# First x chunks loaded among the query weights, up maps loaded four at a time, last block's even rows loaded later

## The chip, the cores and the metric

The kernel runs on all 8 cores of one Trainium2 chip. Each core computes one of the eight sequences of the batch and talks to no other core. The metric is the device time of the slowest core in microseconds (us).

Five engines work side by side on a core, each through its own list of instructions: TensorE (PE, with PEld for its weight loads), VectorE (DVE), ScalarE (ACT), GpSimd (POOL) and SyncE (SP). In this kernel nearly all transfers are issued by SP, one after the other, and a wait of SP holds back every issue behind it. Engines wait for each other by semaphores only.

## The reference

A transformer layer with the normalisation after each half:

```python
q = x @ Wq.T                       # 8 heads of 256
kv = x @ Wkv_down.T                # rank 64
k = kv @ Wk_up.T;  v = kv @ Wv_up.T
attn = softmax(q k^T / 16);  out = (attn v) @ Wo.T
x = layernorm(x + out)
# feed-forward, with a low rank part made of 16 tokens of x itself (tokens 1 to 16)
even, odd = lt[:, ::2], lt[:, 1::2]
m1, m2 = products of even and odd rows, reshaped to the weights' shapes
h = gelu(x @ W1.T + scale * (x . m1));  y = h @ W2.T + scale * (h . m2)
x = layernorm(x + y)
```

x is 8 x 2048 x 1024 float32, the hidden size 4096. Each core has 2048 tokens of 1024 values.

## The kernel before

Large products are done by splitting each operand into a large and a small part that TensorE multiplies at its fast rate; `split_...` functions make these parts, the large one on ACT, the small one on DVE. Some small products (the maps below) run as plain float32 and are recorded as two matmuls each.

**Preparation.** `a_map` (L622) folds the key up map into the query weights: 8 steps `i`, each of four float32 matmuls over four 128-row chunks `fc` of `wq`, into `Pa` or `Pb`. Steps 2p and 2p+1 use chunks 4p to 4p+3. DVE copies the result out (`a_copy`, L888), PE turns it (`a_turn`, L633), ACT and DVE split it into `A1` and `A2` (L1218, L894). Then, for each of four blocks of 512 tokens, PE computes the latent keys and values (`Pe`, L660 and L661, 16 matmuls) and four groups of queries (`Pa` to `Pd`, L674 and L675, 16 matmuls each) from x, of which ACT and DVE make `xA` and `xB` in chunks of 1024 columns (`split_x`, L1228 and L909), four chunks for a block. The keys' matmuls wait for each chunk (`v_xb`).

SP's order in the preparation: the down map `wkvf` (L383), chunk 0 of `wq` (L385), then, once DVE has zeroed `wkup`, 16 loads of 32 KB of the key up map (L389), then chunks 1 to 15 of `wq` (L393), of which 8 to 11 wait for `a_map` step 1 and 12 to 15 for step 3, three small parameters, then x in chunks (L403). `xf` has three buffers, so x chunk 3 is issued when DVE has split chunk 0 (`v_xb`).

**Attention.** 256 units: four blocks of 512 queries (64 units a block), in each 8 heads, in each 8 pairs of key chunks. In a unit PE makes the scores (`psS`, L718), ACT the exponential (`xr`, L1334), ACT or DVE its large part `eA` (L1338 or L1055, by a shared planner, `share_eA`, which adds up what each engine has to do in a unit, `extra_work`), DVE the small part `eB` (L1057), and PE the weighted sums (`psU`, L730 and L731), one unit behind. Beside them further work hangs on unit numbers r within a block. In block 0 it is the output map `b_map` (L745): 32 float32 matmuls on the units of `BMAP`, with the value up map `wvup` as stationary operand; POOL zeroes `wvup` once the first scores are made (L1503), and SP then issues 16 loads of 32 KB (L512). `BTILE` and `WOLOAD` are the units of its evictions and of the weight reloads. In later blocks it is the output projection (`y_map`), residual and normalisation of the block before.

**Block 3** has more. On unit r = 8 and 9 DVE copies 16 transposed columns of the normalised tokens out of PSUM and scales them (`spread_even`, L1024 and L1026), SP writes them to DRAM at r = 11 (`store_even`, L491 and L494, eight DMAs) and at r = 13 loads four of the even rows back, each spread over 128 partitions (`load_even1`, L503, four loads of 128 KB); ACT reads them first at r = 60 (`outer_w1`). In the same stretch SP stores the normalised block 1 (`store_z1`, L445, r = 9 and 12), loads x of block 2 for the residual (`load_xqb`, L439, r = 12 and 14; the half at 14 waits until all of block 1 has landed in DRAM), and loads the normalised tokens back for the feed-forward (`load_z`, L478, r = 15 and 18, ...), which ACT and DVE split (`split_z`, L1301 and L1032) at r = 19, 22, ... in between units.

After the attention the feed-forward runs two blocks of 1024 tokens (L836 and L852).

Of the kernel before, what the change touches and what calls it, by code (L numbers as in the profile page):

```python
# [58 lines left out]

BMAP = {3 + m * 57 // 32: m for m in range(32)}  # L60
BTILE = {3 + (4 * i + 3) * 57 // 32 + 1: i for i in range(8)}
WOLOAD = {3 + (2 * fc - fc % 4 - 4) * 57 // 32 + 1: fc for fc in range(4, 16)}

# [6 lines left out]
def extra_work(u):  # L70

    qi, r = divmod(u, 64)
    act = vec = 0
    if u >= 8 and r % 8 == 2:
        act += 1
    if u >= 16 and r % 16 == 9:
        vec += 1
    if u in SPLIT_AT:
        act += 1
        vec += 1  # L80
    if qi == 0 and r in BTILE:
        act += 1
        vec += 1
    vec += len(NORM.get(u, ()))
    if qi == NQB - 1:
        if r in ZSPLIT:
            act += 1.7
            vec += 1.8
        if r in (8, 9):
            vec += 1.8  # L90
        if r in (60, 62):
            act += 2.1
        if r in (61, 62):
            vec += 1
    i = PIECE.get(u - 1)
    if i is not None and i < 16 and i % 2 == 1:
        vec += 1
    i = PIECE.get(u + 2)
    if i is not None and i >= 16 and i % 2 == 1:
        act += 1  # L100
    return act, vec
# [80 lines left out]
def build_nc():  # L182
# [199 lines left out]
    def sync_program(e):  # L382
# [3 lines left out]
        e.wait_ge(v_zero, 1)  # L386
        for fc in range(16):
            o = fc * 128 + 64 * ((fc // 2) % 2)
            e.dma_start(out=wkup[:, o:o + 64], in_=wku[fc * 128:(fc + 1) * 128, :]).then_inc(s_wku, 16)  # L389
        for fc in range(1, 16):  # L390
            if fc >= 8:
                e.wait_ge(pe_A, 2 * ((fc - 8) // 4) + 2)
            e.dma_start(out=wqs[:, (fc % 8) * D:(fc % 8 + 1) * D],  # L393
                        in_=wq[fc * 128:(fc + 1) * 128, :]).then_inc(s_wq[fc % 8], 16)
# [3 lines left out]
                                               ap=[[0, 128], [1, 1]])).then_inc(s_par, 16)  # L398

        def load_x(n):  # L400
            tb, cp = divmod(n, 4)
            ge(e, v_xb, n - 2)
            e.dma_start(out=xf[:, (n % 3) * 1024:(n % 3 + 1) * 1024].rearrange("p (c t) -> p c t", c=2),  # L403
                        in_=xT[cp * 256:(cp + 1) * 256, tb * QBS:(tb + 1) * QBS].rearrange(
                            "(c p) t -> p c t", p=128)).then_inc(s_xf[n % 3], 16)

# [8 lines left out]

        for n in range(7):
            load_x(n)
# [91 lines left out]
        e.wait_ge(g_wv, 1)  # L509
        for fc in range(16):  # L510
            o = fc * 128 + 64 * ((fc // 2) % 2)
            e.dma_start(out=wvup[:, o:o + 64], in_=wvu[fc * 128:(fc + 1) * 128, :]).then_inc(s_wvu, 16)  # L512
        load_xqb(0, 0)
        load_xqb(0, 1)
        for u in range(NU):
# [14 lines left out]
            if qi == NQB - 1:  # L530
                if r in ZLOAD:
                    load_z(0, ZLOAD[r])
                if r == 11:
                    store_even()
                if r == 13:
                    for i in range(4):
                        load_even1(2 * i)
                if r == 57:
# [74 lines left out]
    def tensor_program(e):  # L613
# [21 lines left out]

        e.wait_ge(s_wku, 256)
        e.wait_ge(g_idn, 2)
# [96 lines left out]
        def b_map(m):  # L734
# [4 lines left out]
            if m == 0:  # L739
                e.wait_ge(s_wvu, 256)  # L740
            if j == 0:
# [118 lines left out]
    def vector_program(e):  # L860
# [37 lines left out]

        for i in range(9):
            if i < 8:  # L900
                a_copy(i)
            if i > 0:
                a_second(i - 1)

        def split_x(n):
# [4 lines left out]
                                   xf[:, (n % 3) * 1024:(n % 3 + 1) * 1024],  # L910
                                   op0=ALU.mult, op1=ALU.add).then_inc(v_xb)

        def q_second(n):
# [13 lines left out]

        for n in range(4):
            split_x(n)
        for tb in range(NQB):  # L930
# [116 lines left out]
        for u in range(NU):  # L1047
# [19 lines left out]
            if qi == NQB - 1:  # L1067
                if r in (8, 9):
                    spread_even(r - 8)
                if r in ZSPLIT:  # L1070
# [138 lines left out]
    def scalar_program(e):  # L1209
        wkv3 = wkvf[:].rearrange("p (c l) -> p c l", l=LR)  # L1210
        e.wait_ge(s_wkv, 16)
        for k in range(2):
            e.activation(out=wkvA[:].rearrange("p (c l) -> p c l", l=128)[:, :, 64 * k:64 * k + 64], in_=wkv3,
                         func=AF.Copy, scale=CS - 1.0).then_inc(a_wkv)
        for i in range(8):
            p, half = divmod(i, 2)
            e.wait_ge(pe_at, i + 1)
            e.activation(out=A1[:].rearrange("p (c m) -> p c m", m=512)[:, 4 * half:4 * half + 4,  # L1218
                                                                        p * 128:(p + 1) * 128],
                         in_=P[2 + i % 2][:].rearrange("p (c m) -> p c m", m=128),  # L1220
                         func=AF.Copy, scale=(CS - 1.0) / 16.0).then_inc(a_A1)

        def split_x(n):
# [6 lines left out]

        for n in range(4):
            split_x(n)
        for tb in range(NQB):
# [48 lines left out]
        def square(q, d):  # L1282
            e.wait_ge(v_r1, DC * q + d + 1)
            ge(e, pe_ss, DC * q + d - 1)
            e.activation(out=sqs[:, (d % 2) * 512:(d % 2 + 1) * 512], in_=xqb[:, d * 512:(d + 1) * 512],
                         func=AF.Square).then_inc(a_sq)
# [263 lines left out]
```

## Time and profile before

| | us |
|---|---|
| median of 3 runs | 1782.24 (1782.03 to 1783.78) |
| the profiled execution | 1783.19 |
| its span on the slowest core, core 6 | 1781.6 |
| spans of the eight cores | 1768.4 to 1781.6 |

| engine, core 6 | busy us | share of the span |
|---|---|---|
| PE | 1665.4 | 93% |
| PEld | 1201.7 | 67% |
| DVE | 1187.6 | 67% |
| ACT | 1148.9 | 64% |
| POOL | 2.5 | 0% |

Times in the views are microseconds from the span's start on core 6 unless another core is named. "SPq" is the time in which SP issues a transfer; the transfer itself lands later. In brackets at the end of a timeline's row stands how long the engine sat idle before it and what released it. PEclk is the granted TensorE clock as a share of full speed (2.4 GHz; the other level is 1.2).

### The profile page before, as it was taken

The page shows a single profiled execution, that of the slowest core. Times are in us where ns is not written, and L with a number is a line of the kernel's source. Part 1 is how long each engine was busy: PE and PEld are TensorE (multiplying, and loading weights), DVE is VectorE, ACT ScalarE, POOL GpSimd, SP SyncE. Part 2 cuts the span into 40 slices and gives each one's busy share as a digit, 9 for nine tenths or more (in the row PEclk, how much of TensorE's full clock was granted, in tenths as well). Part 3 has the DMA queues.
Part 4 walks back from the last instruction along what each step waited for, and adds up shares of the span by engine and source line. Part 5 has one row for each costly group of instructions (what it writes and reads, how often), then busy time and mean ns, then how long its engine had stood idle before and what let it go on. Part 6 is the DMA issues. An engine that isn't in the chain of part 4 may idle for free.

```text
span 1781.6 us, 23205 instructions; the slowest of 8 cores (1768.4 to 1781.6 us)
## 1 busy us (share of the span) xinstructions
PE 1665.4 (93%) x6672; PEld 1201.7 (67%) x6672; DVE 1187.6 (67%) x1396; ACT 1148.9 (64%) x1991; POOL 2.5 (0%) x7
## 2 busy tenths in 40 slices
PE   6897999998998897899999999999999999999993
PEld 2674554664754554677888888875778888888862
DVE  2575889889889787366655675583765567556545
ACT  1564789889888687475665566674676557655441
POOL 0000000000000000000000000000000000000000
PEclk9898999999999998999999999999999999999997
DMA  7434320001202314332322332251243333322102
GB/s 211 150 107 130 103 70 22 16 19 57 70 22 67 113 39 149 99 116 62 119 87 87 90 113 93 74 181 42 80 149 93 90 90 112 101 84 87 36 30 95
DMA packets 83045, 158.21 MB, mean 89 GB/s; under 512 B 19412, under 2 KB 27620, under 8 KB 82920
## 3 DMA queue, kind: packets, MB, share of 16 engines
q1 hardware_dynamic: 78312, 148.33, 27.6%
q10 hardware_dynamic: 4608, 8.39, 1.4%
q8 instruction: 57, 0.93, 0.2%
q14 instruction: 68, 0.56, 0.1%
HBM read 131.36 MB, written 16.88 MB: 83 GB/s over the span
## 4 chain that ended last, share of the span: by engine, by line
PE 82%; ACT 5%; DVE 4%; issue 4%; DMA 3%; SPq 2%; ACTq 0%; DVEq 0%
PE psOa L852 13%; PE psOb L852 13%; PE psHa L836 12%; PE psHb L836 12%; PE psSa L718 3%; PE psUa L730 3%; PE psSb L718 3%; PE psUa L731 3%; PE psUb L730 2%; PE psUb L731 2%; PE psYb L773 2%; PE psYa L769 2%; PE psHb L811 2%; PE psHa L809 2%; ACT xr L1334 1%
## 5 line engine op out<-in xcount | busy, mean ns | idle before, releaser
L1057 DVE SCALAR_TENSOR_TENSOR eB<-eA,xr 128x1024 fp32r<-128x1024 f32 x256 | 310.4, 1223 | 45.9 <-ACT eA L1338 24.3
L836 PE MATMUL psHb<-zt,w1m 128*128 128x512 f32 x1024 | 245.8, 397 | 5.6 <-DVE sqf L1133 3.2
L836 PE MATMUL psHa<-zt,w1m 128*128 128x512 f32 x1024 | 245.8, 397 | 0.4 <-DVE r L1139 0.2
L1106 DVE SCALAR_TENSOR_TENSOR ht<-ht,hf 128x1024 fp32r<-128x1024 f32 x64 | 78.4, 1225 | 234.7 <-ACT ht L1405 234.7
L836 PEld LDWEIGHTS psHb<-zt,w1m 128*128 128x128 f32 x1024 | 193.4, 189 | 53.7 <-issue 8.0
L836 PEld LDWEIGHTS psHa<-zt,w1m 128*128 128x128 f32 x1024 | 193.9, 190 | 47.7 <-issue 1.5
L1311 ACT ACTIVATE w1t<-evb,z1cols 128x128 f32<-128x128 f32 x512 | 162.9, 389 | 15.1 <-DVE w1f L1040 14.9
L1378 ACT ACTIVATE hf<-evb,z1cols 128x128 f32<-128x128 f32 x500 | 158.6, 388 | 20.7 <-DVE ht L1106 20.7
L1334 ACT ACTIVATE xr<-psSa,Ub 128x1024 f32<-128x1024 f32 x128 | 143.5, 1121 | 41.2 <-PE psSa L718 38.9
L852 PE MATMUL psOa<-ht,w2A 128*128 128x512 f32 x512 | 162.8, 400 | 1.9 <-DVE r L1118 1.9
L1387 ACT ACTIVATE w2A<-w2f 128x512 fp32r<-128x512 f32 x128 | 80.6, 629 | 129.3 <-DVE w2f L1096 129.3
L852 PE MATMUL psOb<-ht,w2A 128*128 128x512 f32 x512 | 162.6, 399 | 0.0
L852 PE MATMUL psOa<-ht,w2B 128*128 128x512 f32 x512 | 161.1, 397 | 0.0
L852 PE MATMUL psOb<-ht,w2B 128*128 128x512 f32 x512 | 160.2, 395 | 0.0
L1334 ACT ACTIVATE xr<-psSb,Ub 128x1024 f32<-128x1024 f32 x128 | 143.4, 1120 | 22.5 <-PE psSb L718 16.1
L1101 DVE SCALAR_TENSOR_TENSOR w2B<-w2f,w2A 128x512 fp32r<-128x512 f32 x128 | 88.3, 690 | 81.3 <-ACT w2A L1387 81.3
L730 PE MATMUL psUb<-eA,VTA 128*65 128x512 f32 x256 | 103.5, 404 | 12.1 <-DVE eB L1057 12.0
L852 PEld LDWEIGHTS psOa<-ht,w2A 128*128 128x128 f32 x512 | 97.0, 190 | 26.0 <-issue 4.3
L852 PEld LDWEIGHTS psOb<-ht,w2A 128*128 128x128 f32 x512 | 96.5, 189 | 24.3 <-issue 2.9
L852 PEld LDWEIGHTS psOa<-ht,w2B 128*128 128x128 f32 x512 | 97.1, 190 | 22.2
L852 PEld LDWEIGHTS psOb<-ht,w2B 128*128 128x128 f32 x512 | 96.5, 188 | 21.9
L730 PE MATMUL psUa<-eA,VTA 128*65 128x512 f32 x256 | 103.0, 402 | 2.8 <-DVE eB L1057 2.8
(188 smaller groups left out, 2577.1 us busy)
## 6 DMA issues: line engine op xcount, KB each, us to landing
w1f<-w1p SPq DMA_DIRECT2D x64, 512.0 KB, 4.1
w2f<-w2p SPq DMA_DIRECT2D x128, 256.0 KB, 2.8
wqs<-wq SPq DMA_DIRECT2D x16, 512.0 KB, 7.6
xf<-xT SPq DMA_DIRECT2D x16, 512.0 KB, 5.0
wos<-woT SPq DMA_DIRECT2D x16, 512.0 KB, 4.0
xqb<-xT SPq DMA_DIRECT2D x32, 256.0 KB, 5.0
z1d<-xqb SPq DMA_DIRECT2D x32, 256.0 KB, 5.2
zt<-z1d SPq DMA_DIRECT2D x16, 512.0 KB, 4.8
```

The source lines that it names most:

```text
L718: mm = e.matmul(psS[u % 2][:, j * 512:(j + 1) * 512], ks[:, kc * 128:(kc + 1) * 128], QS[:, h * T + qi * QBS:h * T + (qi + 1) * QBS], star ...
L730: e.matmul(psU[hq % 2][:], VTA[:, vs], eA[:, es_], start=(kp == 0 and j == 0), stop=False)
L731: mm = e.matmul(psU[hq % 2][:], VTB[:, vs], eB[:, es_], start=False, stop=(kp == 7 and j == 1))
L836: mm = e.matmul(half_(h_bank(k), half), w, half_(z_(c, second), half), start=(c == 0 and second == 0), stop=(c == DC - 1 and second == 1))
L852: mm = e.matmul(half_(psO[s], half), w[:, ws], half_(h_(slot, second), half), start=(q == 0 and second == 0), stop=(q == 3 and second == 1))
L1057: e.scalar_tensor_tensor(eB[:, ss], eA[:, ss], -(CS - 1.0), xr[:, ss], op0=ALU.mult, op1=ALU.add).then_inc(v_eb)
L1101: e.scalar_tensor_tensor(w2B[:, ws], w2f[:, ws], CS, w2A[:, ws], op0=ALU.mult, op1=ALU.subtract).then_inc(v_w2)
L1106: e.scalar_tensor_tensor(h_(n % 8, 1), h_(n % 8, 0), -(CS - 1.0), hf[:], op0=ALU.mult, op1=ALU.add).then_inc(v_h)
L1311: op = e.activation(out=w1t[:, c * 128:(c + 1) * 128], in_=evb1[:, b * 128:(b + 1) * 128], func=AF.Copy, scale=z1cols[:, o:o + 1])
L1334: e.activation(out=xr[:, ss], in_=psS[u % 2][:], func=AF.Exp, bias=Ub[:, col:col + 1], scale=1.0).then_inc(a_x)
L1378: op = e.activation(out=even_tmp(m)[:, q * 128:(q + 1) * 128], in_=evb[:, i * 256 + o:i * 256 + o + 128], func=AF.Copy, scale=z1cols[:, b ...
L1387: e.activation(out=w2A[:, ws], in_=w2f[:, ws], func=AF.Copy, scale=CS - 1.0).then_inc(a_w2)
```

## The change

- The 16 loads of each up map (`wku`, `wvu`; 32 KB each) become 4 loads of 128 KB. The rows of 256 bytes stay as they are.
- x chunks 0, 1 and 2 are issued ahead of query weight chunks 6, 7 and 8. ACT splits the first four x chunks after its `a_map` steps 4 to 7, DVE in its steps 5 to 8, in place of after all of them.
- The output map's units in block 0 start at 6, not 3, and are spread by 54/32 of a unit, not 57/32; evictions and reloads follow.
- In block 3 `spread_even` moves from r = 8 and 9 to 9 and 11, `store_even` from 11 to 16, and the four `load_even1` from 13 to 36, 38, 40 and 42. `square` of block 2 gets a wait for the stores, since it writes the tile that they read. The planner's entries follow.

```diff
-BMAP = {3 + m * 57 // 32: m for m in range(32)}
-BTILE = {3 + (4 * i + 3) * 57 // 32 + 1: i for i in range(8)}
-WOLOAD = {3 + (2 * fc - fc % 4 - 4) * 57 // 32 + 1: fc for fc in range(4, 16)}
+BMAP = {6 + m * 54 // 32: m for m in range(32)}
+BTILE = {6 + (4 * i + 3) * 54 // 32 + 1: i for i in range(8)}
+WOLOAD = {6 + (2 * fc - fc % 4 - 4) * 54 // 32 + 1: fc for fc in range(4, 16)}
...
-        if r in (8, 9):
-            vec += 1.8
+        if r in (9, 11):
+            vec += 2.1
...
-        for fc in range(16):
-            o = fc * 128 + 64 * ((fc // 2) % 2)
-            e.dma_start(out=wkup[:, o:o + 64], in_=wku[fc * 128:(fc + 1) * 128, :]).then_inc(s_wku, 16)
+        def load_up(out, w, g, s):
+            o = g * 128 + 64 * (g // 2)
+            e.dma_start(out=out[:].rearrange("p (a r) -> p a r", r=512)[:, :, o:o + 64],
+                        in_=w.rearrange("(a b p) l -> b p a l", b=4, p=128)[g]).then_inc(s, 16)
...
+        for g in range(4):
+            load_up(wkup, wku, g, s_wku)
         for fc in range(1, 16):
+            if fc in (6, 7, 8):
+                load_x(fc - 6)
             if fc >= 8:
                 e.wait_ge(pe_A, 2 * ((fc - 8) // 4) + 2)
...
-        for n in range(7):
+        for n in range(3, 7):
             load_x(n)
...
-        for fc in range(16):
-            o = fc * 128 + 64 * ((fc // 2) % 2)
-            e.dma_start(out=wvup[:, o:o + 64], in_=wvu[fc * 128:(fc + 1) * 128, :]).then_inc(s_wvu, 16)
+        for g in range(4):
+            load_up(wvup, wvu, g, s_wvu)
...
-                if r == 11:
+                if r == 16:
                     store_even()
-                if r == 13:
-                    for i in range(4):
-                        load_even1(2 * i)
+                if r in (36, 38, 40, 42):
+                    load_even1(r - 36)
...
         for i in range(9):
             if i < 8:
                 a_copy(i)
             if i > 0:
                 a_second(i - 1)
+            if i >= 5:
+                split_x(i - 5)
...
-                if r in (8, 9):
-                    spread_even(r - 8)
+                if r in (9, 11):
+                    spread_even((r - 9) // 2)
...
+            if i >= 4:
+                split_x(i - 4)
...
+            if q == NQB - 2 and d == 0:
+                e.wait_ge(s_evd, 128)
```

## Rows read from the trace of the kernel before

**Rows 1.** Windows: stretch, length, busy us of each engine (instructions), PEclk, DMA share, GB/s.

```profile
20.00:50.00 30.00, 30.00 (x88) 14.17 (x86) 9.06 (x14) 3.58 (x6) 0.00 (x0) 1.00 0.75 253
...
55.00:63.00 8.00, 5.49 (x14) 3.78 (x14) 2.95 (x3) 1.08 (x2) 0.00 (x0) 0.68 0.61 197
...
287.00:411.00 124.00, 121.36 (x483) 75.53 (x481) 112.60 (x124) 109.21 (x118) 0.00 (x0) 1.00 0.07 18
```

**Rows 2.** Timeline of PE, preparation: start, us, engine, line, operation, operands, count, [idle before].

```profile
13.57 2.04 PE L622 MATMUL Pa<-wqs,wkup 128*128 128x512 f32 x2 [13.57 <-DMA wkup<-wku]
...
22.68 3.60 PE L622 MATMUL Pb<-wqs,wkup 128*128 128x512 f32 x8
...
50.86 0.63 PE L633 MATMUL Pd<-idn,ATs 128*128 128x128 f32 x4 [0.68 <-DVE ATs L888]
54.60 0.76 PE L660 MATMUL Pe<-xA,wkvA 128*128 128x512 f32 x1 [3.11 <-DVE xB L909]
...
63.64 0.63 PE L674 MATMUL Pa<-xA,A 128*128 128x512 f32 x1
...
68.37 0.39 PE L674 MATMUL Pa<-xA,A 128*128 128x512 f32 x1
68.59 0.39 PE L675 MATMUL Pa<-xB,A 128*128 128x512 f32 x1
```

**Rows 3.** Timeline of SP, preparation: the issues of the up map and query weights.

```profile
3.41 7.45 SPq L389 DMA_DIRECT2D wkup<-wku  x16
10.90 24.95 SPq L393 DMA_DIRECT2D wqs<-wq  x15
```

**Rows 4.** DMA issues from 1 to 14 us: count, KB each, us from issue to landing.

```profile
wkup<-wku SPq DMA_DIRECT2D x16, 32.0 KB, 2.5
wkvf<-wkvT SPq DMA_DIRECT2D x1, 256.0 KB, 3.1
```

**Rows 5.** Timelines of ACT and DVE, preparation: the splits of A and x.

```profile
60.04 1.06 ACT L1228 ACTIVATE xA<-xf 128x1024 fp32r<-128x1024 f32 x1 [5.02 <-DMA xf<-xT]
...
52.29 0.69 DVE L894 SCALAR_TENSOR_TENSOR A<-Pd,A 128x512 fp32r<-128x512 f32 x1 [0.62 <-ACT A L1218]
...
61.20 1.23 DVE L909 SCALAR_TENSOR_TENSOR xB<-xA,xf 128x1024 fp32r<-128x1024 f32 x1 [4.47 <-ACT xA L1228]
```

**Rows 6.** Timeline of all engines, first units of the attention.

```profile
153.74 7.95 SPq L512 DMA_DIRECT2D wvup<-wvu  x16
...
160.28 1.12 ACT L1334 ACTIVATE xr<-psSb,Ub 128x1024 f32<-128x1024 f32 x1 [0.56 <-PE psSb L718]
...
164.98 1.17 PE L745 MATMUL psYa<-wos,wvup 128*128 128x512 f32 x2 [3.92 <-DMA wvup<-wvu]
...
172.55 1.12 ACT L1334 ACTIVATE xr<-psSa,Ub 128x1024 f32<-128x1024 f32 x1
```

**Rows 7.** Timelines of SP and ACT, block 3; last row: a wait of SP's there.

```profile
567.07 2.56 SPq L491 DMA_DIRECT2D evd<-sqs  x4
...
571.08 2.16 SPq L439 DMA_DIRECT2D xqb<-xT  x4
...
576.56 2.36 SPq L503 DMA_DIRECT2D evb<-ev1d  x4
583.13 1.75 SPq L439 DMA_DIRECT2D xqb<-xT  x4
585.06 1.16 SPq L478 DMA_DIRECT2D zt<-z1d  x2
...
593.14 1.06 ACT L1301 ACTIVATE zt<-zt 128x1024 fp32r<-128x1024 f32 x1 [8.08 <-DMA zt<-z1d]
...
SPq L489 <- DVE sqs L1026: 3.4, 1, 3.4
```

**Rows 8.** Waits on core 4, 140 to 175 and 560 to 600: us, times, longest.

```profile
PE psYa L745 <- DMA wvup<-wvu: 2.7, 1, 2.7
...
ACT zt L1301 <- DMA zt<-z1d: 6.2, 1, 6.2
```

More of the change, by code:

```diff
@@ L386, in sync_program, with load_x @@
         e.wait_ge(v_zero, 1)
-        for fc in range(16):
-            o = fc * 128 + 64 * ((fc // 2) % 2)
-            e.dma_start(out=wkup[:, o:o + 64], in_=wku[fc * 128:(fc + 1) * 128, :]).then_inc(s_wku, 16)
+        def load_up(out, w, g, s):
+            o = g * 128 + 64 * (g // 2)
+            e.dma_start(out=out[:].rearrange("p (a r) -> p a r", r=512)[:, :, o:o + 64],
+                        in_=w.rearrange("(a b p) l -> b p a l", b=4, p=128)[g]).then_inc(s, 16)
+        def load_x(n):
+            tb, cp = divmod(n, 4)
+            ge(e, v_xb, n - 2)
+            e.dma_start(out=xf[:, (n % 3) * 1024:(n % 3 + 1) * 1024].rearrange("p (c t) -> p c t", c=2),
+                        in_=xT[cp * 256:(cp + 1) * 256, tb * QBS:(tb + 1) * QBS].rearrange(
+                            "(c p) t -> p c t", p=128)).then_inc(s_xf[n % 3], 16)
+        for g in range(4):
+            load_up(wkup, wku, g, s_wku)
         for fc in range(1, 16):
+            if fc in (6, 7, 8):
+                load_x(fc - 6)
             if fc >= 8:
@@ L398, in sync_program @@
                                                ap=[[0, 128], [1, 1]])).then_inc(s_par, 16)
[L400 to L405, printed above, removed]
         def move_q2(n):
@@ L634, in a_turn @@
             mm.then_inc(pe_at)
-        e.wait_ge(s_wku, 256)
+        e.wait_ge(s_wku, 64)
         e.wait_ge(g_idn, 2)
@@ L739, in b_map @@
             if m == 0:
-                e.wait_ge(s_wvu, 256)
+                e.wait_ge(s_wvu, 64)
             if j == 0:
@@ L897, in a_second @@
                                    op0=ALU.mult, op1=ALU.subtract).then_inc(v_A2)
[L899 to L903, printed above, removed]
         def split_x(n):
@@ L911, in split_x @@
                                    op0=ALU.mult, op1=ALU.add).then_inc(v_xb)
+        for i in range(9):
+            if i < 8:
+                a_copy(i)
+            if i > 0:
+                a_second(i - 1)
+            if i >= 5:
+                split_x(i - 5)
         def q_second(n):
@@ L926, in q_max @@
             e.reduce_max(qpm[:, n:n + 1], P[6 + norm_index(n) % 2][0:2, :], axis=AX.X).then_inc(v_nm)
-        for n in range(4):
-            split_x(n)
         for tb in range(NQB):
@@ L1214, in scalar_program, with split_x @@
                          func=AF.Copy, scale=CS - 1.0).then_inc(a_wkv)
+        def split_x(n):
+            tb, cp = divmod(n, 4)
+            o = (tb % 2) * DC * 512 + cp * 1024
+            e.wait_ge(s_xf[n % 3], 16 * (n // 3 + 1))
+            ge(e, pe_q, 4 * (tb - 1))
+            e.activation(out=xA[:, o:o + 1024], in_=xf[:, (n % 3) * 1024:(n % 3 + 1) * 1024],
+                         func=AF.Copy, scale=1.0 / CS).then_inc(a_xa)
         for i in range(8):
@@ L1221, in scalar_program @@
                          func=AF.Copy, scale=(CS - 1.0) / 16.0).then_inc(a_A1)
-        def split_x(n):
-            tb, cp = divmod(n, 4)
-            o = (tb % 2) * DC * 512 + cp * 1024
-            e.wait_ge(s_xf[n % 3], 16 * (n // 3 + 1))
-            ge(e, pe_q, 4 * (tb - 1))
-            e.activation(out=xA[:, o:o + 1024], in_=xf[:, (n % 3) * 1024:(n % 3 + 1) * 1024],
-                         func=AF.Copy, scale=1.0 / CS).then_inc(a_xa)
-        for n in range(4):
-            split_x(n)
+            if i >= 4:
+                split_x(i - 4)
         for tb in range(NQB):
```

## The prediction, written before the change was run

> **What bounds the kernel now.** TensorE is busy 93% of the span, but a share over stages says little, so I read the stages one by one: first the windows (which engine is full, which clock is granted), then the timeline of each place where PE is not full, then SP's timeline there, since all transfers go through SP. The middle of the attention and the feed-forward keep PE full: block 1 has 121.36 us of PE in 124 us, at full clock [rows 1]. The change touches none of that. It touches three places where PE waits for something that SP issued late.
>
> First, the preparation. PE begins at 13.57, when the key up map lands [rows 2], because SP issues that map in 16 pieces over 7.45 us and the next query chunk only at 10.90 [rows 3]. From 22.68 the map steps run back to back, 3.43 us each and full of PE (the last row's 3.60 less the overlap at its end), until PE has turned the last one at 50.86 + 0.63 = 51.49. Then it waits 3.11 us for the first x split, and within the keys again, because x chunk 3 has not landed: ACT waits 5.02 us for it and DVE 4.47 us for ACT [rows 2, 5]. After that idle time the clock is granted at 0.68 from 55 to 63, that is partly at 1.2 GHz [rows 1], and the first query group starts at 63.64 and ends at 68.98, 5.3 us for 16 matmuls that start 0.22 to 0.23 us apart once the clock is back [rows 2].
>
> Second, unit 3 of the attention: PE stands 3.92 us for the value up map, again issued in 16 pieces over 7.95 us [rows 6]. Third, unit 19 of block 3: ACT stands 8.08 us for the first `load_z`, which SP issues only at 585.06 [rows 7].
>
> **Up maps in four loads, key side.** One issue takes 7.45/16 = 0.47 us, so twelve fewer put query chunk 1 at 5.3 in place of 10.90: 5.6 us earlier. When a 128 KB load lands the trace does not show: 32 KB took 2.5 us and 256 KB in the same 256-byte rows 3.1 us [rows 4]. I take the upper, so with the last issue at 3.41 + 3 x 0.47 = 4.8 the map lands at 7.9, 5.7 us earlier than 13.57. The first step runs at the low clock and waits for its chunks in both cases (the first two records take 2.04 us, against 0.43 each later [rows 2]), so the whole of the map steps shifts by the chunks' 5.6. A burst of 2,048 small rows ahead of the chunks might cost 1.6 of it, and nothing above 6.0 is to be had: **term A1 5.6, bounds 4.0 to 6.0**.
>
> **x among the query weights.** x chunks are as large as weight chunks, 512 KB, and from 20 to 50 the DMA engines moved 253 GB/s at a share of 0.75, which is 337 GB/s while busy, or 1.55 us a chunk [rows 1]. Seven transfers from 5.3, with 3.1 us to land, put weight chunk 6 at 19.3; steps come 3.87 us apart (a step and a turn of 0.44), so step 2 needs it at about 22.7. Chunk 7 comes at 22.4, needed at 23.5. Chunks 8 to 11 wait for step 1 (20.5), queue behind x chunk 2 (24.0) and end at 30.2, needed at 31.3. So the margin is about 1 us, and I cost this at nothing; the price if it fails is a rival below. On ACT and DVE the four splits add 4 x 1.06 and 4 x 1.23 us [rows 5] to engines that are busy 3.58 and 9.06 us of 30 [rows 1]: hidden, except for the end. SP's x chunk 3 now follows the first DVE split (step 5 ends at 20.5 + 4 x 3.87 = 36.0, copy, split of A and split of x take it to about 39.5), and lands some 5 us later [rows 5], ahead of its use.
>
> **The end of the map steps.** On the clock of before: PE is done turning at 51.49 and starts the keys at once. From 50.9 DVE has two splits of A (0.69) and the last two of x (1.23) to do [rows 5], 3.84 us and four hand-overs of 0.1, so until 55.2; the keys' 13th matmul would want the last one at 51.49 + 12 x 0.23 = 54.25. PE waits 1.0. Keys and first queries are 32 matmuls of 0.23, 7.4 us; with the wait 8.4, so they end at 59.9 in place of 68.98. This **term A2 is 9.1**. It stands on the clock staying at 2.4 GHz across waits of 0.7 and 1.0 us, after 28 full microseconds. If it falls for all 32, they take 13.7 and A2 is 2.8; without the wait it is 10.1. Afterwards the order of the stage is that of before and PE is full, so nothing gives it back.
>
> **Value up map and output map.** Four issues end at 153.74 + 4 x 0.5 = 155.7; landing 3.1 us after (158.9), or behind the 2 MB of output weights issued just ahead (about 160), it is there before unit 6, at 162. From unit 5 (160.28) to unit 8 (172.55) are 12.27 us [rows 6]; three units of block 1's length (124/64 = 1.94 [rows 1]) are 5.8, so 6.4 us are lost. Two of the 32 maps that ran in that stretch now come later, into units where PE is nearly full, 0.86 us each: **term B 6.4 - 1.7 = 4.7**. On core 4 the wait is 2.7 [rows 8], which leaves 1.0 as the lower bound; 6.4 is the upper.
>
> **Even rows in block 3.** The load that ACT waits for stands behind the x half at 583.13, and that waited for the stores of block 1 to land. SP came to all this late: it waited 3.4 us for `spread_even`, then spent 567.07 to 571.08 on `store_even`; then the four `load_even1` (2.36 us of issue, beside the wait) put 0.5 MB into the queue in which the stores were still landing, 1.55 us at the rate above [rows 1, 7]. With them gone, the first x half can go 7.4 us earlier; the stores follow DVE's last normalised chunk, at least 4.0 us earlier, and land 1.55 sooner still. So the load moves up by 5.5 to 9 us, where ACT lacks 8.08. I take all of it, being nearer the upper end, since the first x half, 1 MB, is then out of the stores' way too: **term C 8.1, bounds 5.5 to 9**. Core 4's wait of 6.2 [rows 8] lies inside. What is moved costs: eight issues (4 us) at r = 16, behind the first `load_z` and ahead of the second, which is wanted only at r = 22; four loads between r = 36 and 42, 0.6 us each, behind the queue's own waits and 18 units ahead of their use; two `spread_even` of the same work, one unit or two later and still ahead of `y_map` at r = 13, which waits in any case for a later DVE result; the new wait in `square` at r = 30 is for stores issued 14 units before. The planner moves a few `eA` from one engine to the other. I cost these at nothing; if DVE's crowding at r = 9 shows, it is one 1.2 us instruction.
>
> **Sum.** 5.6 + 9.1 + 4.7 + 8.1 = 27.5 us. The profiled execution took 1783.19, so it would take 1755.7; it lies 0.95 above the median of 1782.24, so the median goes to 1754.7, say **1755**. Core 6 has the longest waits and loses most, but core 4, with 3.1 us less to win at B and C, starts from 1770.3, so the slowest core stays near this sum.
>
> **Rivals.** (1) *PE waits for weight chunks.* If the rate is below 337 GB/s with eight cores on the same weights, the three x chunks (4.65 us) come out of A1, and idle time pulls the clock down as it did at 54.60, so that A2 is 2.8: 1755 + 4.65 + 6.3 = 1766. Against it: by the rate of the row each weight chunk has about 1 us in hand. (2) *Block 3's stall moves.* The stores follow DVE, which is crowded at r = 9 to 11, and only half of C comes: 1759. (3) *The merged loads are bound by their 256-byte rows,* not by their issue, and land as late as 16 did: A1 and most of B gone, 1755 + 5.6 + 3.7 = 1764. Against it stands the 256 KB load that landed in 3.1 us [rows 4]. (4) *Slower:* the map steps lose the full clock. PE now starts on a thinner supply of weights; if the clock stays at the level of the first step, seven steps cost 3.43 us more each, 24.0, and A2 is 2.8, which adds 6.3: 1785. It needs the low clock in six or more of the eight steps to reach the time of before. For it: the clock was low through the first step, while PE waited for chunks. Against: from 20 to 50 it was granted in full [rows 1].
>
> On rivals 1 and 4 the Trainium skill bears, TensorE: Matmul & The Clock Gate, section HAM oscillation: where a batch of matmuls waits for its next slice of weights, the clock is halved for each batch that follows. By that rule an x chunk ahead of the weights is dear, and the sum would be rival 4's 1785 if every step had to wait. The trace agrees as far as it goes, with 0.68 granted after the wait of 3.11 us; whether a wait of 1 us does it, no row shows.
>
> **How the numbers follow.** Forecast 0.73, with its own range of 1749 to 1761; rival 1 0.08, rival 2 0.10, rival 3 0.05, rival 4 0.04. The upper bounds of all terms together give 1782.2 - 31.5 = 1751, and 2 us are left for the spread of the cores: 1749 below. Above, 1766 takes in rivals 1 to 3; the lower bounds together (13.3 us) would give 1769, which I leave out with rival 4. A change within 0.2% (3.6 us) cannot be told from none; it is 0.01, slower 0.04, faster 0.95.
>
> **What would show it.** Right: SP's query chunk 1 at about 5.3; the first map matmul at 8; keys that start within 0.2 us of the last turn and wait once, about 1 us; the first query group done near 54.3; full clock from 20 to 60; the attention's first unit some 14.7 us earlier; no wait of PE for `wvup`; no wait of ACT for `zt` at unit 19. Wrong: a wait of PE for `wqs` in steps 2 to 5, a low clock after 20, a wait of ACT for `zt` over 2 us, or block 0 longer than before less 5.

## The result, and the profile after

The changed kernel takes 1775.43 us (median of 20 executions, 1757.39 to 1951.39) beside 1783.67 us for the kernel before in the same comparison: ratio 0.9904, 95% interval 0.9881 to 0.9927. It is faster, as forecast, but by 8 us in the median where 27.5 were forecast, and the median lies above the range. In eleven of the 20 executions of the changed kernel two to six cores, in neighbouring pairs, were granted less clock than the rest, and those took 1775 us and more, while the nine in which all cores show a mean clock of about 0.98 took 1757.4 to 1765.6. The profiled execution (1790.37 us) is one of the eleven: on six of its cores the clock was 0.81 for long stretches. From its view of spans and mean granted clocks by core:

```profile
core 0: 1778.2 us, clock 0.966
...
core 2: 1745.2 us, clock 0.984
...
core 5: 1788.8 us, clock 0.949
```

Its windows from 706 to 868 us, core 0 and then core 2 (columns as in [rows 1]):

```profile
706.00:868.00 162.00, 158.10 (x563) 124.17 (x562) 79.58 (x97) 85.04 (x182) 0.00 (x0) 0.80 0.30 79
...
706.00:868.00 162.00, 160.28 (x664) 124.17 (x663) 93.36 (x114) 100.99 (x224) 0.00 (x0) 1.00 0.28 89
```

PE is as busy on both, 158 and 160 of 162 us, but at 0.80 it does 563 matmuls where core 2 does 664. No wait explains the missing 101 (the 0.80 is 0.81 for 155 us, with 6.8 us at 0.50 between). To see what the change does, a core must be read that was granted its clock throughout: cores 2 and 3 of this execution, or the whole kernel profiled again on other chips.

Core 2, timeline of PE in the preparation (answers [rows 2]):

```profile
9.75 2.05 PE L627 MATMUL Pa<-wqs,wkup 128*128 128x512 f32 x2 [9.75 <-DMA wkup<-wku]
...
18.63 3.60 PE L627 MATMUL Pb<-wqs,wkup 128*128 128x512 f32 x8
...
26.82 1.10 PE L627 MATMUL Pa<-wqs,wkup 128*128 128x512 f32 x2 [1.58 <-DMA wqs<-wq]
...
48.54 0.63 PE L638 MATMUL Pd<-idn,ATs 128*128 128x128 f32 x4 [0.68 <-DVE ATs L893]
48.93 0.48 PE L665 MATMUL Pe<-xA,wkvA 128*128 128x512 f32 x1
...
52.71 0.47 PE L665 MATMUL Pe<-xA,wkvA 128*128 128x512 f32 x1 [0.57 <-DVE xB L908]
53.02 0.40 PE L666 MATMUL Pe<-xB,wkvB 128*128 128x512 f32 x1
```

The map lands at 9.75 in place of 13.57, step 1 starts at 18.63 in place of 22.68, but the last turn comes at 48.54 against 50.86: of the 4 us won at the start half is gone, and the wait of 1.58 for a weight chunk is where. Keys start at once after the last turn, wait once, 0.57 us, and the matmuls stay at 0.4 us.

Its timeline of SP and the windows of two stretches (answer [rows 3, 7] and [rows 1]):

```profile
3.41 2.04 SPq L390 DMA_DIRECT2D wkup<-wku  x4
5.49 4.00 SPq L407 DMA_DIRECT2D wqs<-wq  x5
...
557.61 0.33 SPq L485 DMA_DIRECT2D zt<-z1d  x1
```

```profile
20.00:50.00 30.00, 27.74 (x91) 13.72 (x90) 12.53 (x17) 7.52 (x12) 0.00 (x0) 1.00 0.71 246
54.00:62.00 8.00, 8.00 (x38) 6.15 (x37) 4.98 (x7) 6.33 (x11) 0.00 (x0) 1.00 0.42 126
```

Query chunk 1 is issued at 5.49. From 54 to 62 the clock is full, where [rows 1] had 0.68. The first `load_z` goes out at 557.61 in place of 585.06; 19.7 us of that is that this core reaches unit 208 sooner (555.6 for 575.3), so within block 3 it goes 7.8 us earlier. And the two stalls of [rows 6, 7] are gone (timelines of ACT, PE and ACT again):

```profile
149.11 1.12 ACT L1341 ACTIVATE xr<-psSb,Ub 128x1024 f32<-128x1024 f32 x1 [0.79 <-PE psSb L723]
...
154.25 1.11 ACT L1341 ACTIVATE xr<-psSa,Ub 128x1024 f32<-128x1024 f32 x1
...
154.24 1.02 PE L750 MATMUL psYa<-wos,wvup 128*128 128x512 f32 x2
...
571.57 1.06 ACT L1308 ACTIVATE zt<-zt 128x1024 fp32r<-128x1024 f32 x1
```

Units 5 to 8 take 5.14 us (149.11 to 154.25) against 12.27; neither PE at its first `wvup` matmul nor ACT at its first `zt` has idle time before it.

Where the time went, by means over the eight cores: the profile of before against that of the whole change on another chip, where every core was granted 0.98 to 0.99 (run e13_whole_d below), read from each core's timelines:

| point | before | whole change | gained in between | forecast |
|---|---|---|---|---|
| last matmul of the map's last turn | 51.3 | 50.7 | 0.6 | A1 5.6 |
| unit 0 of the attention | 150.1 | 141.7 | 7.8 | A2 9.1 |
| unit 208 (block 3, unit 16) | 573.1 | 557.7 | 7.0 | B 4.7 |
| unit 255 | 689.3 | 664.4 | 9.5 | C 8.1 |
| end of the core | 1775.8 | 1756.4 | -5.5 | 0 |

The sum is 19.4 us, where 27.5 were forecast. Two lines are wrong by 5 us each: the first and the last. The two profiles are of different chips. On one and the same chip the mean of the eight cores fell by 21 us, on each of three chips (executions with every core at 0.974 or more: 1777.3 to 1756.2 beside e13_whole_d, and likewise beside e12_whole_c and e5_whole_b), so the last line may be 1 to 2 us too large. The experiments look for both, and for whether the 0.81 belongs to the change.

### The profile page after: what moved, and what is told of

It is laid out like the page before. It is cut to its first block, busy times and chain, and to the rows that moved or that the text cites. A ratio compares the mean times of both kernels' runs of the same rounds, so it can differ in the third digit from the quotient of the medians.

```text
span 1788.8 us, 23182 instructions; the slowest of 8 cores (1745.2 to 1788.8 us)
## 1 busy us (share of the span) xinstructions
PE 1691.6 (95%) x6672; PEld 1222.2 (68%) x6672; DVE 1190.0 (67%) x1395; ACT 1149.6 (64%) x1992; POOL 2.5 (0%) x7
## 4 chain that ended last, share of the span: by engine, by line
PE 84%; DVE 4%; ACT 4%; DMA 3%; issue 3%; SPq 1%; ACTq 0%; DVEq 0%
PE psOa L857 13%; PE psOb L857 13%; PE psHb L841 12%; PE psHa L841 12%; PE psSb L723 3%; PE psSa L723 3%; PE psUb L735 3%; PE psUa L735 3%; PE psUb L736 3%; PE psUa L736 3%; PE psYb L778 2%; PE psYa L774 2%; PE psHb L816 2%; PE psHa L814 2%; ACT xr L1341 1%
## 5 line engine op out<-in xcount | busy, mean ns | idle before, releaser
L841 PEld LDWEIGHTS psHa<-zt,w1m 128*128 128x128 f32 x1024 | 193.8, 189 | 48.4 <-issue 2.4
```

The costliest lines, as they stand in the source:

```text
L841: mm = e.matmul(half_(h_bank(k), half), w, half_(z_(c, second), half), start=(c == 0 and second == 0), stop=(c == DC - 1 and second == 1))
```

## Experiments

All runs are of one comparison each with the kernel before on the same chip; ratios are to it, with 95% intervals. Kernels of one chip stand together.

### The parts, alone and together

The edits are the hunks of the diff: e2 and e9 have the preparation only, e3 and e10 only the value up map and the output map's units, e4 and e11 only the even rows:

```diff
 e2, e9:   +for g in range(4): load_up(wkup, wku, g, s_wku)
           +if fc in (6, 7, 8): load_x(fc - 6)
           +if i >= 5: split_x(i - 5)      (ACT: i >= 4, i - 4)
 e3, e10:  +for g in range(4): load_up(wvup, wvu, g, s_wvu)
           +BMAP = {6 + m * 54 // 32: m for m in range(32)}
 e4, e11:  +if r == 16: store_even()
           +if r in (36, 38, 40, 42): load_even1(r - 36)
```

> The whole change again. Theory: the three stages gave what was forecast, and what is missing is a granted clock of 0.81 for some 160 us on one or two pairs of cores, which costs about 20 us of the slowest core. Then executions fall into two groups, one near 1758 to 1765 with all cores at 0.98, one near 1775 to 1785 with a pair at 0.965, and the kernel before on the same chip shows the second group seldom. Rival one: the 0.81 belongs to the chip at that time and not to the kernel; then the kernel before has it as often, near 1800. Rival two: the stages gave less; then no execution comes under 1765.

> The preparation's part alone (key up map in four loads, x chunks among the query weights, splits inside the map steps). Theory, from the cores of the changed kernel's trace that keep 0.98: the first unit comes 11 to 12 us earlier, so 1771 where no pair of cores falls to 0.81. Forecast as on record: 14.7, so 1768. If the preparation is what brings the 0.81 about, half of the executions show it here and few do in the two other parts alone.

> The output map's part alone (value up map in four loads, maps on units 6 to 58). Theory: the wait of PE for the value up map goes, 5 to 7 us, so 1776; forecast on record 4.7, so 1778. If block 0 gives more because maps and scores no longer meet at the start, 8 us. If this part brings the 0.81 clock about, half of the executions are 20 us over that.

> The even rows' part alone (stored at unit 16, loaded at 36 to 42, spread at 9 and 11). Theory: ACT's wait at unit 19 of block 3 goes, 8 to 10 us, so 1773; forecast on record 8.1, so 1775. Rival: the stall moves to another load, then 4 us. If this part brings the 0.81 clock about, half of the executions are 20 us over that.

Measured, beside 1818.55 us for the kernel before: the whole change 1798.78, the preparation 1812.83 (ratio 0.9944, 0.9902 to 0.9987), the value map 1813.8 (0.999, 0.9916 to 1.0064, inconclusive), the even rows 1812.08. The whole change gains 19.8 us. This chip grants less to every kernel; the spans and clocks of the profile with the preparation alone:

```profile
core 1: 1807.0 us, clock 0.946
...
core 4: 1775.6 us, clock 0.968
```

The kernel before shows 0.94 to 0.97 on every core here too. So a lower clock is granted without the change as well, and the share of each part can't be read on this chip. The same four kernels on another one:

> The preparation's part alone, a second time, in the hope of a chip that keeps 0.98. From the stages of the whole change: first unit 8 to 9 us earlier in the mean of the cores (150.1 to 142), so 9 us under the kernel before if nothing is given back; if cores that arrive in step at the turn to the feed-forward pay for it there (4 us longer from the last unit to the end in the whole change), 5. Forecast on record 14.7.

> The output map's part alone, a second time. From the stages: units 0 to 8 take 13.6 us in place of 18 to 24, units 8 to 64 as long as before, so 6 to 7 us under the kernel before. Forecast on record 4.7.

> The even rows' part alone, a second time. From the stages: units 208 to 216 of the attention take 19.5 us in place of 26, and units 216 to 255 take 88 in place of 90.5, so 8 to 9 us under the kernel before. Forecast on record 8.1.

> The whole change a third time beside its parts. If the parts add up, 22 to 26 us under the kernel before. For the granted clock of 0.81 on a pair of cores: theory, it strikes the kernel before about as often as this one on the same chip; rival, it strikes this one in half of its executions and the kernel before in a tenth, as in the first comparison.

Measured beside 1787.04: preparation 0.9963 (0.9944 to 0.9982), value map 0.996 (0.994 to 0.9979), even rows 0.9952 (0.9914 to 0.9989), the whole change 0.9887 (0.9853 to 0.992; median 1763.72). None of the four profiles shows 0.81. The parts add up to 1.3% and the whole gives 1.1%, the same within the intervals: no part undoes another. In their timelines the preparation brings unit 0 8.8 us forward (150.1 to 141.3), the value map shortens units 0 to 8 from 20.3 to 13.9, the even rows units 208 to 255 from 116.2 to 106.9. Each is 2 to 3 us longer than before from the first feed-forward matmul on (1083.4, 1084.3, 1084.5 against 1081.2).

### What the key side's terms are worth

e5 is the whole change again; e6 issues x chunks 0 to 2 just ahead of weight chunk 8, behind chunk 7; e7 puts the splits behind the map steps; e8 loads the key map in 16 pieces.

```diff
 e6:  -if fc in (6, 7, 8): load_x(fc - 6)
      +if fc == 8:
      +    for n in range(3): load_x(n)
 e7:  -    if i >= 5: split_x(i - 5)
      +for n in range(4): split_x(n)
 e8:  -for g in range(4): load_up(wkup, wku, g, s_wku)
      +for fc in range(16): e.dma_start(out=wkup[:, o:o + 64], ...)
```

> The whole change once more, for a second look at the clock. On the chip of the first comparison the kernel before fell to a granted 0.81 as well, at many places. Theory: the 0.81 belongs to places where a pair of cores draws most, it is there in every version, and how often it strikes differs from chip to chip; the gain is 20 to 24 us wherever before and after are struck alike. Rival: the change itself brings it; then here too the kernel before keeps 0.98 on all cores in executions where this one falls to 0.965 on a pair.

> The whole change with x chunks 0 to 2 issued behind query weight chunk 7, in place of ahead of 6, 7 and 8. Theory: the wait of PE for weight chunk 7 (1.6 to 2.8 us in the changed kernel) goes, and the keys start 1.6 to 2.8 us earlier; nothing else moves, so 2 us under the whole change. Rival: weight chunks 8 to 11 then wait behind three x chunks and step 4 stands for as long; then no difference.

> The whole change, but with the four splits of x behind the map steps again. Theory: the keys wait for the first split as before (3 us) and for x chunk 3, which is issued only after the first split (5 us), and the clock falls: the first query group is done 8 to 10 us later than with the whole change, the forecast's term A2 of 9.1. Rival for the clock: if full work of PE from 18 to 134 us without a break is what brings the 0.81 about, it is rarer here than in the whole change.

> The whole change with the key up map in 16 loads again; the value up map stays in four. Theory: the first map matmul comes at 13.6 in place of 9.8 to 10.3, all later ones with it, less what PE then no longer waits for weight chunk 7 (1.6 to 2.8): 1 to 2.5 us over the whole change. Forecast on record for this part: 5.6.

Measured beside 1789.79: e5 0.9863 (0.9839 to 0.9887), e6 0.9864 (0.9839 to 0.9888), e7 0.9898 (0.9869 to 0.9927), e8 0.9897 (0.9877 to 0.9917). With the splits last, core 0's timeline of PE and its window show the stall of before:

```profile
54.46 0.47 PE L665 MATMUL Pe<-xA,wkvA 128*128 128x512 f32 x1 [3.11 <-DVE xB L908]
```

```profile
54.00:62.00 8.00, 5.49 (x16) 4.04 (x17) 3.81 (x4) 1.93 (x2) 0.00 (x0) 0.77 0.59 196
```

It costs 8.4 us at unit 0 (150.7 against 142.3): term A2 stands. For A1, PE's timelines of core 0 in e8 and then in e6:

```profile
13.96 3.88 PE L628 MATMUL Pa<-wqs,wkup 128*128 128x512 f32 x4 [13.96 <-DMA wkup<-wku]
...
32.22 1.10 PE L628 MATMUL Pa<-wqs,wkup 128*128 128x512 f32 x2 [2.68 <-DMA wqs<-wq]
```

```profile
31.21 5.68 PE L628 MATMUL Pa<-wqs,wkup 128*128 128x512 f32 x8 [2.08 <-DMA wqs<-wq]
```

With the old map loads and x among the weights the last turn (its last matmul, as in the table) comes at 54.9 in the mean, 3.5 us later than in the kernel before, and 3.5 us later than in e5, the whole change on the same chip. With x behind chunk 7 the wait is not gone: it moves to chunk 8, from step 2 to step 4, and the last turn comes at 50.3, 1.1 us before that of e5. So the merge gives 3.5 us on this chip, and the x chunks cost about as much where they stand ahead of weights that are still wanted.

### The merge without x, and x behind later weights

e17 is the kernel before with only the key map merged. e18 is the whole change with the x chunks behind weight chunks 9, 11 and 12, whose issue waits for finished steps (and with the even rows late, as in e15 below).

```diff
 e17:  (before) +for g in range(4): load_up(wkup, wku, g, s_wku)
 e18:  -if fc in (6, 7, 8): load_x(fc - 6)
       +if fc in (9, 11, 12): load_x((9, 11, 12).index(fc))    (behind the load of wqs)
```

> The kernel before with one edit: the key up map in four loads. x chunks stay behind all weight chunks and the splits behind the map steps. Theory (the merge is worth about 5 us, and in the whole change the three x chunks ahead of the later weight chunks take 3.5 of it back in one slow map step): first map at 10.2 to 10.6, every map step after it 4.5 to 5.0 us earlier than before, no slow third step, last turn near 46.5 in the mean of the cores against 51.3; the keys still wait 3.4 us for the first split, so the first unit is 4 to 5 us earlier and the end 2 to 5 us. Rival (the weights come no faster than before, whatever is issued ahead): the later steps lose the gain without any x chunk, last turn at 50 to 51.

> The whole change with the even rows' loads at F1 k = 1, and the first three x chunks issued behind weight chunks 9, 11 and 12, which wait for finished map steps, in place of ahead of chunks 6, 7 and 8. Theory (what x costs is that it stands ahead of weights that PE is short of): steps 3 to 5 start 3 to 4 us earlier than in the whole change, last turn at 46.5 to 48.5 in place of 50.2 to 50.7, if the splits then keep up the first unit at 138 to 139, and the end at 1757 to 1760. Rival (the sum of the bytes ahead of the last weight chunk decides, not their order, as when they stood behind chunk 7): last turn at 50 again, or the splits hold ACT and DVE and the turns wait for them; end 1760 to 1763.

Measured beside 1785.75: e17 1782.08 (0.9958, 0.9926 to 0.9991), last turn at 46.7 in the mean, 4.6 us earlier than before. Core 0's PE, in the whole change (e13) and then in e17:

```profile
22.34 1.88 PE L627 MATMUL Pa<-wqs,wkup 128*128 128x512 f32 x4
25.25 1.10 PE L627 MATMUL Pa<-wqs,wkup 128*128 128x512 f32 x2 [1.03 <-DMA wqs<-wq]
28.28 2.05 PE L627 MATMUL Pa<-wqs,wkup 128*128 128x512 f32 x2 [1.93 <-DMA wqs<-wq]
...
30.97 5.19 PE L627 MATMUL Pb<-wqs,wkup 128*128 128x512 f32 x8
```

```profile
20.74 3.60 PE L627 MATMUL Pa<-wqs,wkup 128*128 128x512 f32 x8
...
24.61 3.60 PE L627 MATMUL Pb<-wqs,wkup 128*128 128x512 f32 x8
```

And their windows from 20 to 36 us, e13 first:

```profile
20.00:36.00 16.00, 13.05 (x30) 5.66 (x29) 2.77 (x4) 1.20 (x2) 0.00 (x0) 0.79 0.91 291
```

```profile
20.00:36.00 16.00, 16.00 (x52) 7.87 (x51) 5.53 (x8) 2.39 (x4) 0.00 (x0) 1.00 0.75 266
```

Without x ahead of it, step 2 runs in 3.60 us; with x it waits twice, the clock falls to 0.79 over the stretch, and the eight matmuls of the next step take 5.19 us. From 20 to 36 us PE issues 30 matmuls and not 52, although the DMA engines move more (291 against 266 GB/s): more arrives, but x is among it.

Core 0 is the worst of the eight. The wait is on all cores of e13, the fall of the clock on three of them (0, 3 and 4); core 6 waits as long, and its next step takes 3.60 us at a clock of 1.00:

```profile
23.61 1.10 PE L627 MATMUL Pa<-wqs,wkup 128*128 128x512 f32 x2 [1.43 <-DMA wqs<-wq]
26.23 1.10 PE L627 MATMUL Pa<-wqs,wkup 128*128 128x512 f32 x2 [1.53 <-DMA wqs<-wq]
...
27.60 3.60 PE L627 MATMUL Pb<-wqs,wkup 128*128 128x512 f32 x8
```

In the mean step 3 starts at 29.4 in e13 and at 26.1 in e17, and the last turn comes at 50.7 and 46.7. The splits of x, which e17 has later too, are not what does it: e7 has them last and its last turn at 51.9. That settles where A1 went: 4.0 us to the x chunks.

e18 gives 0.9858 (0.9779 to 0.9936), an interval too wide to rank it; its profiled execution, with all cores at 0.98, took 1754.22, the lowest of any profile here, and the three of its six executions with every core at 0.98 took 1754.2 to 1759.7. Steps 3 to 5 start 4.0 to 4.3 us earlier than in e13 (means), then a short wait returns in step 6, and the last turn comes at 48.4 (mean), unit 0 at 139.4 against 141.7. Its PE, core 0:

```profile
31.57 3.60 PE L628 MATMUL Pb<-wqs,wkup 128*128 128x512 f32 x8
...
37.12 1.10 PE L628 MATMUL Pa<-wqs,wkup 128*128 128x512 f32 x2 [0.65 <-DMA wqs<-wq]
```

### What is given back at the feed-forward

The idea: two cores of a pair that reach the turn from the attention to the feed-forward at about the same time load each other's transfers; before, stalls that differ from core to core kept them apart. e14 restores one such stall (the value map in 16 pieces, products at the old units); e15 moves four 128 KB loads out of the burst at the turn; e16 adds the order of e6 to that.

```diff
 e14:  -for g in range(4): load_up(wvup, wvu, g, s_wvu)   (and BMAP, BTILE, WOLOAD of before)
 e15:  -for i in range(4): load_even(0, i)                (ahead of the feed-forward's loop)
            load_w1(k + 3)
       +    if k == 1:
       +        for i in range(4): load_even(0, i)
```

> The whole change again, beside the three others. Theory (cores that reach the turn to the feed-forward together slow each other's transfers): 20 to 23 us under the kernel before, cores of a pair within 3 us of each other at unit 255, mean time from the first feed-forward matmul to the end 1084 to 1088 us against 1081 before. Rival (what is missing is all a lower granted clock on some pairs, nothing is given back at the turn): mean of that time 1081 as before wherever the clock is 0.98.

> The preparation and the last block's even rows as in the whole change, but the value up map in 16 loads and its products at the units of before: the stall at units 5 to 8, which differs from core to core, is back. Theory (spread of the cores): the first units lose 7 us on the whole, the cores of a pair stand further apart at unit 255 (5 us or more in the mean), the time from the first feed-forward matmul to the end falls to about 1082, and the end is only 3 to 5 us above the whole change. Rival (parts add up): 7 us above the whole change, and the tail as long as there.

> The whole change, and the four loads of the second projection's even rows (evb, 128 KB each), which stand ahead of the feed-forward loop in SP's order, are issued at F1 k = 1 behind load_w1(4), a few us later and out of the burst at the turn; they are first read at k = 4. Theory (the burst of transfers at the turn is what in-step cores wait for): zt's last chunk lands in 6 us instead of 8 to 10 on cores in step, the tail falls by 3 to 6 us on those, and the end is 1 to 5 us under the whole change. Rival (the order of those loads doesn't matter, the wait is for the norm's chain or for the loads ahead of them): tail and end as in the whole change; if F1 k = 4 then waits for evb, 1 to 3 us slower.

> The whole change with both: the first three x chunks issued behind weight chunk 7, and the even rows' loads at F1 k = 1. Theory: the preparation's 1.1 us (mean) to 2.9 us (slowest core) that the x chunks cost, which the weights-first run gave back at the turn, is now kept: 2 to 6 us under the whole change. Rival (whatever is won before the turn is given back there, whichever loads stand in the burst): end within 1 us of the whole change.

Measured beside 1785.22: e13 1765.25 (0.9888, 0.9875 to 0.9901), e14 1772.56 (0.9918, 0.9904 to 0.9932), e15 1760.96 (0.9864, 0.9851 to 0.9877), e16 1761.6 (0.9862, 0.9848 to 0.9876). The waits on core 2 of e13 from 664 to 724 (engine, line, waited for: us, times, longest), then the landing of its loads there (line, count, KB each, median us from issue). Its neighbour reaches unit 255 1.3 us earlier:

```profile
DVE w1f L1045 <- DMA w1f<-w1p: 8.2, 2, 7.8
...
PE psYa L766 <- DVE xqb L1001: 6.3, 1, 6.3
ACT zt L1308 <- DMA zt<-z1d: 6.1, 1, 6.1
```

```profile
evb<-evd SPq DMA_DIRECT2D x4, 128.0 KB, 8.8
```

The same two views of the kernel before, core 3, 683.4 to 743.4, whose neighbour is 3.9 us away:

```profile
DVE w1f L1040 <- DMA w1f<-w1p: 4.1, 2, 3.8
...
ACT zt L1301 <- DMA zt<-z1d: 3.7, 1, 3.7
...
PE psYa L761 <- DVE xqb L996: 3.1, 1, 3.1
```

```profile
evb<-evd SPq DMA_DIRECT2D x4, 128.0 KB, 4.9
```

And of e15, core 3, 665 to 725, neighbour 1.5 us away:

```profile
ACT zt L1309 <- DMA zt<-z1d: 6.1, 1, 6.1
...
DVE w1f L1046 <- DMA w1f<-w1p: 3.0, 2, 2.4
...
PE psYa L767 <- DVE xqb L1002: 1.9, 2, 1.7
```

```profile
evb<-evd SPq DMA_DIRECT2D x4, 128.0 KB, 3.7
```

On this core of the whole change the three waits are 1.6 to 2 times those of before, and the same loads land in 8.8 and not 4.9 us. It is the farthest: over the eight cores these loads land in 4.3 to 5.9 us before and in 4.6 to 8.8 in e13. With the even rows' loads later, the wait for `w1f` falls from 8.2 to 3.0 and PE's wait for `xqb` from 6.3 to 1.9, with a neighbour as near; the wait for `zt` stays at 6.1. The end is 4.3 us lower. So part of the 5.5 us is the four `evb` loads, which stand in SP's order ahead of the next first-projection weights: e15 shows that, and that the part is small. In the mean 3.3 us are won in the first 85 us after unit 255, but 2 of them are lost again by the end, so the feed-forward falls by 1 us only (1086.7 to 1085.7), and the rest of the gain is that the cores differ less (the longest span is 1758.8 and not 1762.3).

At the end e14 went as the rival said: its stall costs 7.3 us there and 7.7 at unit 8, full price. The theory's signs came in part: the cores of a pair stand 5.6 us apart at unit 255 in the mean, where e13 has 2.0, and the feed-forward is 2.5 us shorter (1084.2), but the slowest core pays the stall. Spreading cores by a stall is no gain. e16 has its end within 1 us of e15, as its unit 0 is (141.0 against 141.3); so it decides nothing on whether time won earlier is given back.

That it is two cores of a pair which meet rests on a count only: over the 44 pairs of the eleven profiles without 0.81 (before, e5 to e14), the mean time from the first feed-forward matmul to the end is 1089 us for the 11 pairs less than 2 us apart at unit 255, 1085 for 12 pairs 2 to 3.5 us apart, 1082 for the 21 further apart. It fits, but no run set the distance by itself. Two things fit less well: the preparation and the even rows alone (e9, e11) have their pairs 5.5 and 6.6 us apart, where the kernel before has 6.3, and still a feed-forward 2.2 and 3.3 us longer. And e18, whose even rows are as late as those of e15, has a feed-forward of 1081.5, that of before, with its pairs 3.4 us apart (e15: 1.2). So not every gain ahead of the feed-forward is given back there.

## Why the prediction was wrong, point by point

**Direction and most of the mechanism: right.** All three stalls were where [rows 2, 6, 7] put them, and all three are gone. The signs listed under what would show it came true for query chunk 1 (5.49 for 5.3), the keys (no wait at the start, one of 0.57 for 1.0), full clock from 54 to 62, no wait for `wvup`, none for `zt` (in e13 on six of the eight cores, 0.5 and 1.1 us on the others). The one that failed first is the first map matmul, 9.7 to 11.8 for 8; the first unit came 8.4 us earlier, not 14.7; and a wait of PE for `wqs` in step 2 and a low clock after 20 (0.79 on core 0 of e13) stood on the list of what would prove it wrong.

**A1: the step that failed.** Two things in it. The merged map was to land 3.1 us after its last issue, the upper of two measured landings [rows 4]; 128 KB took 4.2 us in the median (core 2 of the changed kernel; its row of landings reads:

```profile
wkup<-wku SPq DMA_DIRECT2D x4, 128.0 KB, 4.2
```

columns as in [rows 4]). Alone the merge is worth 4.6 us (e17), within the bounds of 4.0 to 6.0. The step that failed is the next one, x among the weights at nothing: it cost 4.0 us (e13 against e17). Its margin of 1 us was worked out with 337 GB/s, the rate of [rows 1] from 20 to 50 us divided by its share of 0.75, as though the engines ran at that from the first chunk on. The window of core 0 in e13 says what the first 19 us carry:

```profile
5.00:24.00 19.00, 12.10 (x24) 4.47 (x24) 3.37 (x5) 2.37 (x4) 0.00 (x0) 1.00 0.85 239
```

At 239 GB/s a chunk of 512 KB (524 thousand bytes) takes 2.19 us, not 1.55: seven of them are 4.5 us later than forecast, and the margin is gone. The other cores of e13 moved 227 to 281 GB/s there, all below 337. Rival 1 priced this at 4.65 us and got it nearly to the size (3.5 to 4), but was given 0.08, and its second half, low clock in the keys, did not come: where the clock falls, it falls around map step 3 and is back by 36 us (core 0 has 1.00 from 36 to 60). The Trainium skill, TensorE: Matmul & The Clock Gate, section HAM oscillation, tells of a kernel whose matmuls wait for the next slice of an operand, and whose next batch starts at half the clock after each such wait; its waits, 3 to 5 us, are longer than those named here. The trace agrees in part: the clock falls after waits of 1.03 and 1.93 us on core 0 (5.19 us for a step of 3.60), not after 1.43 and 1.53 on core 6 of the same execution, nor after the waits of 0.57 in the keys or 1.58 on core 2 of the changed kernel, whose stretch from 20 to 50 stays at 1.00.

**A2: right, a little large.** 7.8 us for 9.1; e7 gives 8.4 by itself.

**B: undersized.** 7.0 us between unit 0 and unit 208, against 4.7 and an upper bound of 6.4. The stall was 6.4 as worked out; the 1.7 us charged for two maps in later units did not show, nor in e10 (units 8 to 208 take 401.5 us against 402.7 before).

**C: right, a little small.** 6.8 us in units 208 to 216 and 2.7 in units 216 to 255, where 8.1 stood for all. Of the latter 1.8 is in the step from unit 254 to 255 (6.56 to 4.77 us); what shortens it was not tried. B and C together brought 3.7 us more than forecast, which hides as much of what A1 and the last stage lack; that is luck.

**Nothing gives it back: wrong.** The prediction followed each edit to the end of its own stage and took the feed-forward as untouched. It is 5.5 us longer in the mean by the table, which may be 1 to 2 us too much. Nothing of it was changed. The same loads land later; about 1 us of that is the place of the `evb` loads in SP's order (e15), which was the same before. Why that place and the rest cost more now stays open: the count points to cores that arrive together, and e9, e11 and e18 show that this isn't all.

**The sum with these sizes** is 0.6 + 7.8 + 7.0 + 9.5 - 5.5 = 19.4, and 1782.24 less that is 1762.8. The whole change measured 0.9888, 0.9887 and 0.9863 of before on three chips (20 to 25 us), and the executions of the first comparison at full clock lie around 1761. The 0.81 is the remaining 14 us of the median there. No step of the prediction speaks of it. It is not settled why it fell on eleven of those executions and on few of the kernel before: that kernel too ran at a lower clock, on all cores of the chip of e1 to e4 and on single pairs elsewhere. On the four later chips a pair lost clock by itself in 2 of 17 executions of the whole change and in 4 of 63 of the kernel before, too few to tell, and the profiles of e5 to e18 don't show the 0.81. No run ties it to an edit.

**Which kernel.** e15 beats both: 0.9864 of before, with an interval that just overlaps that of the whole change on the same chip (up to 0.9877; from 0.9875), and every execution of it (1760.18 to 1762.68) under every one of the whole change (1762.89 to 1768.49). e18 may be lower still (1754.2 to 1759.7 with every core at 0.98, on another chip).

## What to carry to other kernels

A load put ahead of others is free only by the rate that the queue has at that moment: take it from the window of that stretch, not from a later one. Where stalls that differ by core are removed, look at the next place where all cores load at once, and what stands there in the queue ahead of the loads that are waited for. Before a median is explained, look at the granted clock of each core.

## What was not expected of the hardware

Pairs of neighbouring cores are at times granted 0.81 of full speed, not one of the two levels, while others have 1.00: in the profiled execution of the changed kernel for 171 us on end on core 6 and 183 on core 7, and the windows above have 563 matmuls at it for 664. Two waits of 1.03 and 1.93 us for weights took the clock down on one core, and two of 1.43 and 1.53 us left it at 1.00 on another core of the same execution. Four 128 KB loads of 256-byte rows landed 4.2 us after issue in the median, where 32 KB took 2.5 [rows 4], and the first weight load behind them held SP for 1.79 us on that core, the next three for 0.43 each, as much as before. The four `evb` loads of 128 KB landed in 4.9 us on core 3 of before, 8.8 on core 2 of e13 and 3.7 on core 3 of e15, where they are issued some 10 us later.
